# The last chunk of layers 1 and 2 over all 128 partitions with zero weights, and an index load moved behind the weight loads in the prologue

## What was changed

- The unit (L, 18, 1, 1) becomes (L, 18, 2): two whole chunks. VectorE makes one product of 128 x 1024 in place of one of 128 x 512 and one of 64 x 512. TensorE contracts chunk 19 over 128 rows. The lower 64 rows of its weights are set to zero at the start, and the load of those rows is left out; the input rows under them are loaded before and after.
- In the prologue the index load of block 1 moves behind the weight loads of layers 1 and 2 and behind the save of block 0's rows.
- The weights of layer 0 get a semaphore of their own. ScalarE rounds layer 0's weights and copies the transposed rows of block 0 before it waits for the weights of layers 1 and 2.
- GpSimd gathers 14 fields of block 1 (before: 28) ahead of its first layer 0 tile, 12 (6) within its second and 13 (5) behind that.

In the specifications of units the last number goes throughout; where the diff below has "..." only such unpacking and unchanged lines are left out.

```diff
 
     S, L = True, False
-    UNITS0 = [(S, 0, 2, 0), (S, 2, 2, 0), (S, 4, 2, 0), (L, 6, 1, 0)]
-    UNITS2A = [(S, 0, 2, 0), (L, 14, 2, 0), (S, 2, 2, 0), (L, 16, 2, 0), (S, 4, 2, 0), (L, 18, 1, 1)]
-    UNITS2B = [(S, 6, 2, 0), (L, 8, 2, 0), (L, 10, 2, 0), (L, 12, 2, 0)]
-    UNITS1 = UNITS2A + [(S, 6, 2, 0), (L, 10, 2, 0), (S, 8, 2, 0), (L, 12, 2, 0)]
+    UNITS0 = [(S, 0, 2), (S, 2, 2), (S, 4, 2), (L, 6, 1)]
+    UNITS2A = [(S, 0, 2), (L, 14, 2), (S, 2, 2), (L, 16, 2), (S, 4, 2), (L, 18, 2)]
+    UNITS2B = [(S, 6, 2), (L, 8, 2), (L, 10, 2), (L, 12, 2)]
+    UNITS1 = UNITS2A + [(S, 6, 2), (L, 10, 2), (S, 8, 2), (L, 12, 2)]
     LATE = slice(6, 14)
     UNITS = [UNITS0, UNITS1, UNITS2A + UNITS2B]
     CHUNKS = [C0, C1, C1]
-    SPLIT_CHUNKS = [sum(n for split, _, n, _ in u if split) for u in UNITS]
...
+        w_pad = sem("w_pad")
+        w0_in = sem("w0_in")
...
-        W_LOADS = 3 * U0 + 1 + 2 * sum(len([*pieces(0, SPLIT_CHUNKS[n]), *pieces(SPLIT_CHUNKS[n], C1)]) for n in (1, 2))
+        W0_LOADS = 3 * U0 + 1
+        W_LOADS = 2 * sum(len([*pieces(0, SPLIT_CHUNKS[n]), *pieces(SPLIT_CHUNKS[n], C1)]) for n in (1, 2))
...
-                self.split, self.chunk, self.full, self.half = spec
+                self.split, self.chunk, self.chunks = spec
...
             n = SPLIT_CHUNKS[0]
             for u in range(U0):
                 to, of = slice(u * U0_ROWS, u * U0_ROWS + FIELDS), slice(u * FIELDS, (u + 1) * FIELDS)
-                sp.dma_start(staged[0][to, :, :], w_cin0[0][of, 0:n, :]).then_inc(w_in, 16)
-                sp.dma_start(w[0][to, :, :], w_cin0[0][of, n:C0, :]).then_inc(w_in, 16)
-                sp.dma_start(w0_swapped[to, :, :], w_cin0[1][of, :, :]).then_inc(w_in, 16)
-            sp.dma_start(bias[:, :], b_cin).then_inc(w_in, 16)
-            load_ids(1)
+                sp.dma_start(staged[0][to, :, :], w_cin0[0][of, 0:n, :]).then_inc(w0_in, 16)
+                sp.dma_start(w[0][to, :, :], w_cin0[0][of, n:C0, :]).then_inc(w0_in, 16)
+                sp.dma_start(w0_swapped[to, :, :], w_cin0[1][of, :, :]).then_inc(w0_in, 16)
+            sp.dma_start(bias[:, :], b_cin).then_inc(w0_in, 16)
             sp.wait_ge(w_rolled, W_SAVES * 16)
             for n in (1, 2):
                 for out, start, stop in ((staged[n], 0, SPLIT_CHUNKS[n]), (w[n], SPLIT_CHUNKS[n], C1)):
-                    for c, m in pieces(start, stop):
+                    for c, m in [*pieces(start, stop)]:
                         for a in range(2):
+                            m -= a * (c + m == C1)
                             first = w_rows[n - 1][roll(c) + a * (HALF - FIELDS), 0:1, :]
                             rolled = bass.AP(first.tensor, first.offset,
                                              [[(HALF + 1) * P, HALF], [ROLL * HALF * P, m], [1, P]])
                             sp.dma_start(out[a * HALF:(a + 1) * HALF, c - start:c - start + m, :],
                                          rolled).then_inc(w_in, 16)
             save_rows(0)
+            load_ids(1)
             sp.wait_ge(xT_saved, XT_SAVES * 16)
             load_x3(0, 0)
...
-            BLOCK1 = (28, 34)
+            BLOCK1 = (14, 26)
             pool.wait_ge(idx_in, 16)
             gather(range(FIELDS))
             pool.wait_ge(transposed, XT_HALVES)
...
             act.nop().then_inc(z2_read, 1)
-            act.wait_ge(w_in, W_LOADS * 16)
             act.wait_ge(w0_ready, 2)
-            for n in range(3):
-                r = ROWS[n]
-                nc.scalar.activation(w_hi[n][0:r, :, :], staged[n][0:r, :, :], ACT.Copy).then_inc(w_hi_ready, 1)
+            nc.scalar.activation(w_hi[0][0:R0, :, :], staged[0][0:R0, :, :], ACT.Copy).then_inc(w_hi_ready, 1)
             for t in range(XT_HALVES):
                 save_transposed(0, t)
+            act.wait_ge(w_in, W_LOADS * 16)
+            for n in (1, 2):
+                nc.scalar.activation(w_hi[n][:, :, :], staged[n][:, :, :], ACT.Copy).then_inc(w_hi_ready, 1)
...
             for part in (staged[0], w[0], w0_swapped):
                 nc.vector.memset(part[0:R0, :, :], 0.0).then_inc(w0_zero, 1)
-            dve.wait_ge(w_in, W_LOADS * 16)
+            for part in (w[1], w[2]):
+                nc.vector.memset(part[HALF:P, part.shape[1] - 1, :], 0.0).then_inc(w_pad, 1)
+            dve.wait_ge(w0_in, W0_LOADS * 16)
...
             for n in range(3):
                 r = ROWS[n]
                 dve.wait_ge(w_hi_ready, n + 1)
+                if n > 0:
+                    dve.wait_ge(w_pad, 2)
+                    dve.wait_ge(w_in, W_LOADS * 16)
                 nc.vector.tensor_tensor(w_lo[n][0:r, :, :], staged[n][0:r, :, :], w_hi[n][0:r, :, :],
                                         ALU.subtract).then_inc(w_lo_ready, 1)
...
-                c, n = u.chunk, u.full
-                last = nc.vector.tensor_tensor(out[:, 0:n, :], xk[:, :].unsqueeze(1).to_broadcast([P, n, COLS]),
-                                               xbc[:, b, c:c + n, :], ALU.mult)
-                if u.half:
-                    last = nc.vector.tensor_tensor(out[0:HALF, n, :], xk[0:HALF, :], xbc[0:HALF, b, c + n, :],
-                                                   ALU.mult)
-                last.then_inc(ready, 1)
+                c, n = u.chunk, u.chunks
+                nc.vector.tensor_tensor(out[:, 0:n, :], xk[:, :].unsqueeze(1).to_broadcast([P, n, COLS]),
+                                        xbc[:, b, c:c + n, :], ALU.mult).then_inc(ready, 1)
...
-                    for j in range(u.full + u.half):
+                    for j in range(u.chunks):
                         ch = u.chunk + j
-                        r = slice(0, HALF if j == u.full else P)
                         start = begins and m == 0 and j == 0
-                        stop = ends and m == len(units) - 1 and j == u.full + u.half - 1
+                        stop = ends and m == len(units) - 1 and j == u.chunks - 1
                         if u.split:
-                            last = split_chunk(z[:, :], w_hi[n][r, ch, :], w_lo[n][r, ch, :], p_hi[r, u.buf, j, :],
-                                               p_lo[r, u.buf, j, :], start, stop)
+                            last = split_chunk(z[:, :], w_hi[n][:, ch, :], w_lo[n][:, ch, :], p_hi[:, u.buf, j, :],
+                                               p_lo[:, u.buf, j, :], start, stop)
                         else:
-                            last = nc.tensor.matmul(z[:, :], w[n][r, ch - SPLIT_CHUNKS[n], :], prod[r, u.buf, j, :],
+                            last = nc.tensor.matmul(z[:, :], w[n][:, ch - SPLIT_CHUNKS[n], :], prod[:, u.buf, j, :],
                                                     start=start, stop=stop)
```

More of the change, by code:

```diff
@@ L58, in cin_tower @@
     CHUNKS = [C0, C1, C1]
-    SPLIT_CHUNKS = [sum(n for split, _, n, _ in u if split) for u in UNITS]
+    SPLIT_CHUNKS = [sum(n for split, _, n in u if split) for u in UNITS]
     ROWS = [R0, P, P]
@@ L289, in load_unit0 @@
             def load_unit0(i, t, k):
-                _, c, n, _ = UNITS0[k]
+                _, c, n = UNITS0[k]
                 first = x_dram[i, U0 * c:U0 * c + 1, t * COLS:(t + 1) * COLS]
@@ L862, in contract0 @@
             def contract0(g, t, k, j):
-                split, c, n, _ = UNITS0[k]
+                split, c, n = UNITS0[k]
                 z = z0[t % 2][:, :]
```

## What the kernel has to compute

```python
e = jnp.stack([tbl_0[ids[:, 0]], tbl_1[ids[:, 1]], ...], axis=1)   # (2048, 39, 16)
x0 = xk = e
for idx, (W, b) in enumerate([(w0, b0), (w1, b1), (w2, b2)]):      # W: (39, 39 or 64, 128)
    z = jnp.einsum('bhd,bkd,hks->bsd', x0, xk, W) + b[None, :, None]
    z = relu(z)
    if idx != 2:
        xk = z[:, :64, :]
        direct.append(z[:, 64:, :])
    else:
        direct.append(z)
z = jnp.sum(jnp.concatenate(direct, axis=1), axis=-1)              # (2048, 256)
h = jnp.concatenate([z, dense_ctx], axis=1)
h = jnp.maximum(h @ W_top1 + b_top1, 0.0)
h = jnp.maximum(h @ W_top2 + b_top2, 0.0)
y = h @ W_top3
```

## The kernel as it stood

| what | before |
|---|---|
| device time, median of 3 runs | 2648.04 us (2647.06 to 2648.21) |
| profiled execution: its own time / its span | 2648.82 us / 2647.1 us |
| mean granted TensorE clock | 0.995 |
| TensorE matmul (PE) busy | 2502.9 us (95%), 7872 instructions |
| TensorE weight load (PEld) busy | 1456.2 us (55%) |
| VectorE (DVE) busy | 2214.7 us (84%) |
| ScalarE (ACT) busy | 1105.3 us (42%) |
| GpSimd (POOL) busy | 1747.6 us (66%) |
| chain that ended last | PE 89%, all others 1% or less |
| main DMA queue (q1) | 505.83 MB, 66.4% of 16 engines' span |
| 64-row products of VectorE (line 728) | 128 of 673 ns; the 512-column product before each 681 ns, an undivided one of two chunks 1215 ns |
| a gather on GpSimd (line 444) | one per field, every 1.25 us |

### Profiler output for the unedited kernel

The page is one execution under the profiler, slowest core; times in us unless marked ns, Lnnn a source line. Parts: engine busy times, 40 slices in busy tenths (PEclk is TensorE's granted clock), DMA queues, the critical chain, the costliest instruction groups (busy, mean ns, idle before and its releaser), DMA issues.

```text
span 2647.1 us, 27778 instructions
## 1 busy us (share of the span) xinstructions
PE 2502.9 (95%) x7872; PEld 1456.2 (55%) x7872; DVE 2214.7 (84%) x1999; ACT 1105.3 (42%) x1284; POOL 1747.6 (66%) x1262
## 2 busy tenths in 40 slices
PE   0289899999999999999999999999999999999999
PEld 0145555556555555555555555555555555555543
DVE  0377799999999999999999989999999989999950
ACT  0134344444444444444444444444444444444422
POOL 5477678676867777676767767676767767645310
PEclk9989999999999999999999999999999999999999
DMA  6777477778866687877766887777667887666410
GB/s 166 184 203 223 136 235 204 206 193 219 223 197 201 195 235 192 204 206 228 200 204 201 210 220 201 206 205 232 199 187 211 211 210 211 210 208 205 131 49 0
DMA packets 302510, 513.34 MB, mean 194 GB/s; under 512 B 31481, under 2 KB 67310, under 8 KB 302476
## 3 DMA queue, kind: packets, MB, share of 16 engines
q1 hardware_dynamic: 281548, 505.83, 66.4%
q0 software_dynamic: 20928, 7.12, 2.9%
HBM read 489.11 MB, written 32.06 MB: 197 GB/s over the span
## 4 chain that ended last, share of the span: by engine, by line
PE 89%; POOL 1%; issue 1%; DVE 1%; ACT 1%; DMA 1%; SPq 0%; POOLq 0%; ACTq 0%; DVEq 0%
PE z L854 44%; PE z L820 14%; PE z L822 13%; PE z L821 13%; PE z L877 2%; PE z L951 1%; POOL emb L444 1%; DVE p_lo L736 1%; PE tp L814 0%; PE z L939 0%; PE z L941 0%; DVE prod L725 0%; PE z L940 0%; PE sprod L960 0%; POOL p_lo L484 0%
## 5 line engine op out<-in xcount | busy, mean ns | idle before, releaser
L854 PE MATMUL z<-prod,w 128*128 128x512 f32 (+1 forms) x2816 | 1329.7, 597 | 0.0
L602 ACT ACTIVATE p_hi<-sprod 128x1024 fp32r<-128x1024 f32 x576 | 589.1, 1023 | 860.9 <-DVE sprod L725 854.0
L820 PE MATMUL z<-p_hi,w_hi 128*128 128x512 f32 (+1 forms) x1536 | 825.3, 537 | 59.6 <-DVE p_lo L736 25.6
L725 DVE TENSOR_TENSOR sprod<-z,xbc 128x1024 f32<-128x1024 f32 x576 | 709.9, 1233 | 141.8 <-ACT z L569 111.2
L736 DVE TENSOR_TENSOR p_lo<-sprod,p_hi 128x1024 fp32r<-128x1024 f32 x576 | 705.2, 1224 | 103.7 <-ACT p_hi L602 99.7
L854 PEld LDWEIGHTS z<-prod,w 128*128 128x128 f32 (+1 forms) x2816 | 522.9, 189 | 485.7 <-issue 435.6
L725 DVE TENSOR_TENSOR prod<-z,xbc 128x1024 f32<-128x1024 f32 (+1 forms) x704 | 781.5, 1118 | 0.0
L484 POOL TENSOR_TENSOR p_lo<-sprod,p_hi 120x1024 fp32r<-120x1024 f32 x189 | 450.6, 2384 | 470.1 <-ACT p_hi L585 469.3
L444 POOL DMA_INDIRECT emb<-tbl,idx x624 | 593.9, 952 | 219.4 <-issue 182.3
L822 PE MATMUL z<-p_hi,w_lo 128*128 128x512 f32 (+1 forms) x1536 | 609.8, 397 | 0.0
L821 PE MATMUL z<-p_lo,w_hi 128*128 128x512 f32 (+1 forms) x1536 | 607.9, 396 | 0.0
(11 more groups left out here) (51 smaller groups left out, 469.5 us busy)
## 6 DMA issues: line engine op xcount, KB each, us to landing
xbc<-x_transposed SPq DMA_DIRECT2D x192, 768.0 KB, 10.9
xroll<-x_transposed SPq DMA_DIRECT2D x192, 512.0 KB, 10.7
xbc<-x_transposed SPq DMA_DIRECT2D x192, 512.0 KB, 10.4
xbc<-x_transposed SPq DMA_DIRECT2D x64, 1024.0 KB, 7.9
x_transposed<-xT SPq DMA_DIRECT2D x64, 312.0 KB
xroll<-x_transposed SPq DMA_DIRECT2D x64, 256.0 KB, 12.4
xbc<-x_transposed SPq DMA_DIRECT2D x64, 256.0 KB, 11.2
x<-x_transposed SPq DMA_DIRECT2D x192, 80.0 KB
```

What stands on the lines that cost most here:

```text
L602: nc.scalar.activation(p_hi[:, u.buf, :, :], sprod[:, :, :], ACT.Copy).then_inc(hi_ready, 1)
L725: last = nc.vector.tensor_tensor(out[:, 0:n, :], xk[:, :].unsqueeze(1).to_broadcast([P, n, COLS]), xbc[:, b, c:c + n, :], ALU.mult)
L820: nc.tensor.matmul(out, w_hi, hi, start=start, stop=False)
L854: last = nc.tensor.matmul(z[:, :], w[n][r, ch - SPLIT_CHUNKS[n], :], prod[r, u.buf, j, :], start=start, stop=stop)
```

## Forecast, written ahead of the run

The prediction took TensorE, busy for 95% of the span, to set the pace of the body. From 2648 us it took 49 (body) and 16 (prologue net of gathers) to 2583, less what the first tiles miss: 2584 us, between 2568 and 2606.

## Timing with the edit

Faster: a run takes 1.7% less time than it did.

The changed kernel takes 2601.6 us (median of 4 runs, 2599.87 to 2603.77) against 2648.03 us before (4 runs): a ratio of 0.9828, 95% interval 0.9815 to 0.984, so 46.4 us faster. The profiled execution took 2603.77 us itself, its span is 2602.0 us. Forecast were 2584 us, between 2568 and 2606 us: the direction and the range held, the gain came out 18 us smaller than the 64 us forecast, and the result lies 4 us inside the upper bound.

The account below looks back on a forecast made before the run.

Parts of the forecast that it names:

- The price of the switch: TensorE in layers 1 and 2: contracting a 64-row second chunk costs 0.39 us more, 2.34 us against 1.95 us.
- The number of tiles: Body: the switch of row count goes away 128 times (64 tiles, two layers), 128 x 0.385 = 49 us.
- no stall of TensorE from 265 us on: Body: between 265 us and the perceptron at the end, the waits show no stall of TensorE.
- VectorE has 1.2 us or more in hand at each unit: Body: VectorE, saving about 18 us by its merged product, has this slack and should keep up with TensorE.
- The prologue's first half: Prologue: weights load during the gathers, so the save of transposed rows starts near 59 us, about 22 us earlier.
- The cost of the moved gathers: Tile 1: 17.5 us of gathers move behind its products; with about 13 us of margin TensorE stalls some 5 us.
- the first tiles: After the prologue: they run at VectorE's pace and give a little less, taking the forecast from 2583 to 2584 us.
- The rival of the prediction: VectorE becomes the pace, eats the 49 us, and displaced gathers outweigh the prologue's gain: about 2655 us; slower given 0.02.

## Review

### Why the prediction was right, and where its steps were off

**The main cause.** The kernel is 46.4 us faster, and 39 to 42 us of it come from TensorE no longer contracting a 64-row chunk among 128-row ones twice per tile. The stretch around that chunk took 2.34 us with 64 rows and 1.95 us with 128, although half of the 128 rows hold zeros. With the 128-row chunk as the only change the kernel took 2608.23 us, 39.2 us less than 2647.46 us; with everything of the change but TensorE over 64 rows it took 2643.53 us. VectorE's single product of 1215 ns for 681 + 673 ns gives nothing by itself: with it and 64 rows on TensorE the steady tile stayed at 37.26 us. Whether the gain needs it no run shows. The cost sits at both changes: ahead of the 64-row chunk and again behind it TensorE's weight loads paused for 0.76 us, for 0.24 us with 128 rows. The Trainium skill, "TensorEngine Tiling (Array Packing)", lists tiles of 64 rows as a mode of their own and says that changing the mode drains TensorE (section "Tiling Modes"); row tiling is for a contraction of up to 64 rows (section "Performance Considerations"). By that, 72 rows ought to be as cheap as 128, and the run with 72 rows agrees: 592 ns for one matmul, pauses of 0.24 us, a tile of 36.49 us, 2601.83 us in all. The pauses fit a drain, but that they are one is not shown by any run.

**The price of the switch was read right.** Taken from the starts of matmuls in the trace of before, 0.385 us twice per tile forecasts 0.77 us; the steady tile went from 37.26 to 36.47 us, 0.79 us. The mean duration of the 64-row matmul (641 for 593 ns) would have given 256 x 48 ns = 12 us, less than a third of what was gained. The durations of pipelined matmuls are modelled; the starts hold what the switch costs.

**The number of tiles it counts in was too high.** The prediction multiplied by all 64 tiles, 49 us, and took about one us off for the first ones. The kernel with the chunk alone gained 39.2 us. In the first five tiles TensorE waits for other engines, and the saving goes into the wait: these tiles are 41 to 50 us long, and from the first to the sixth start of the last layer 0 chunk, which TensorE contracts once per tile, they add up to 221.0 us before and 220.9 us with the chunk alone. That is 5 x 0.79 = 4 us not gained. The prediction read no stall of TensorE from 265 us on; the trace of the kernel before has one of 8.88 us, behind gathers and a product on GpSimd:

```profile
303.94 0.95 POOL L444 DMA_INDIRECT emb<-tbl,idx  x1 [0.30 <-issue]
304.91 2.35 POOL L484 TENSOR_TENSOR p_lo<-sprod,p_hi 120x1024 fp32r<-120x1024 f32 x1
...
307.31 0.79 PE L820 MATMUL z<-p_hi,w_hi 120*128 120x512 f32 x1 [8.88 <-POOL p_lo L484]
```

Later, in every fourth tile, 13 in all, 0.48 us of the 0.79 us is lost (36.95 for 36.47 us), 6 us together. 4 + 6 us is the distance from 49 us to the 39.2 us gained. The timeline of the kernel after in such a tile:

```profile
1115.01 1.06 ACT L589 ACTIVATE p_hi<-sprod 120x1024 fp32r<-120x1024 f32 x1 [3.31 <-POOL sprod L481]
...
1115.98 1.00 ACT L606 ACTIVATE p_hi<-sprod 128x1024 fp32r<-128x1024 f32 x1
...
1117.02 1.23 DVE L741 TENSOR_TENSOR p_lo<-sprod,p_hi 128x1024 fp32r<-128x1024 f32 x1 [1.66 <-ACT p_hi L606]
...
1118.30 0.51 PE L825 MATMUL z<-p_hi,w_hi 128*128 128x512 f32 x1 [0.17 <-DVE p_lo L741]
```

GpSimd's product comes late behind that tile's gathers, ScalarE, bound to its order, waits 3.31 us for it, and VectorE's low part reaches TensorE too late. That this order of work costs the tile its 0.48 us is read from the trace; no run took the gathers away there. The row lists 0.17 us of wait, counted from the modelled end of the matmuls ahead. The same place before:

```profile
1137.48 1.23 DVE L736 TENSOR_TENSOR p_lo<-sprod,p_hi 128x1024 fp32r<-128x1024 f32 x1 [1.23 <-ACT p_hi L602]
...
1138.78 0.80 PE L820 MATMUL z<-p_hi,w_hi 128*128 128x512 f32 x1
```

There the low part was done at 1138.71 us and TensorE took it at 1138.78 us without a wait: a margin of 0.07 us. The prediction said that VectorE has 1.2 us or more in hand at each unit. That holds in the tile from 1044.90 us on, where the smallest margin is 1.20 us, and not in this one two tiles further.

**The prologue's first half was right.** The index load had held the weight loads behind the gathers, and ScalarE's wait for all weights had held the save of the rows. With both removed, the forecast was a save near 59 us and a lead of 22 us; the save started at 57.30 in place of 81.17 us and the first contraction at 75.00 for 99.89 us, 24.9 us earlier.

**The cost of the moved gathers failed as a step.** The prediction charged 5 us: 17.5 us of gathers moved behind the products, less 13 us of margin before the transposes that need them. They cost 17.6 us: the same kernel with 28, 6 and 5 fields for 14, 12 and 13 took 2584.03 us. The transposes showed no wait; with the old split they started at 174.61 us and the last gather of the new split was issued at 176.95 us, so a stall there, had the tile been as short, would have lain inside the larger one. What waited were the products that GpSimd makes behind each group of gathers: ScalarE rounds them in program order ahead of products of layers 1 and 2, so GpSimd's delay went on to ScalarE (12.92 us), VectorE (11.27 us) and TensorE (11.05 us), and the tile grew from 44.33 to 63.31 us. With the old split it took 42.79 us: 17.9 us less of waits, and 2.6 us less of TensorE's busy time at a granted clock of 0.96 for 0.87. The stall of 8.88 us in the kernel before is of the same kind. Gathers ahead of GpSimd's first tile cost GpSimd nothing, as after 28 of them it still waited 6.79 us for rows, though the rows came 2.4 us later with 28 than with 14, and TensorE's last layer 0 chunk of the very first tile 2.5 us later. So the prologue part is worth 24.2 us alone and 6.6 us with this split.

**The sum.** Forecast: 49 for the body, 22 for the earlier start, -5 for the gathers, -1 for the first tiles. That is 65 us; the prediction wrote 22 less 5 as 16 and forecast 64 us. Measured, from kernel to kernel: 39.2 us for the chunk, 24.2 us for the prologue with the old split, -17.6 us for the new split. These are successive differences, so that they end at the 45.9 us between 2647.46 and 2601.6 us says nothing on whether the parts are independent. The run with TensorE over 64 rows tests that: the chunk is worth 41.9 us in the changed kernel and 39.2 us in the kernel before, so they are, within 3 us; the 41.9 us rest on one run. The range held because it was wide enough for a body that was 9 us and a gather term that was 13 us too favourable, with 2 us from the earlier start the other way; that is luck for the gather term, whose mechanism was wrong.

**The rival of the prediction** was that VectorE would become the pace and eat the 49 us, at 2655 us. It did not: VectorE is busy for 94% of a steady tile (34.31 of 36.47 us), and the tile is still 0.79 us shorter. TensorE's listed waits for it from 400 us on sum to 3.2 us. What came true of the rival is small in the body, the 6 us of the 13 tiles, and larger in the early blocks, where the moved gathers took back 17.6 of 24.2 us.

### What to carry to other kernels

Price a change on a pipelined engine by the distance between starts of its neighbours, not by the mean duration of the instruction. A short remainder that changes TensorE to 64 rows can cost more than the whole chunk padded with zero weights; a few rows above 64 were enough here. Before work is moved on an engine off the critical path, follow what that engine makes next and who takes it in program order: the first consumer of the moved work may have margin while the product behind it has none. A margin read in one tile does not hold for the others: look for the smallest.

### What the runs showed of the hardware that was not expected

- A 72-row fp32 matmul of 512 columns between 128-row ones costs what a 128-row one does (592 ns, tile 36.49 us); a 64-row one adds 0.39 us to the stretch around it. The step lies between 64 and 72 rows. In the perceptron of the kernel before, 16-row matmuls of 512 columns show 640 ns, for 592 ns of the 128-row ones beside them.
- The 0.39 us lie at two places: TensorE's weight loads pause for 0.76 us ahead of the 64-row chunk and for 0.76 us behind it, and for 0.24 us at a 72-row or a 128-row one.
- The three kernels with 128 rows, which differ in prologue and gather split, have steady tiles of 36.47 us to within 0.02 us, and the two with 64 rows 37.26 us to within 0.01 us: the steady tile can be read from one pair of starts, if it is not the one in four with transposes or the one in four with the late product.
